# Expert part: the gathers of token rows stand one tile further ahead in GpSimd's order

## The edit

GpSimd issues four gathers, not three, ahead of its loop, and in step i of the loop the gather of tile i+4, not i+3, in front of the add of tile i. The two `e_x` buffers, the waits of each gather and add, and all other engines' programs stay as they are.

```diff
-                AHEAD = ROWS + 1
+                AHEAD = ROWS + 2
                 for i in range(AHEAD):
                     fetch(i)
                 for i in range(NST):
                     if i + AHEAD < NST:
                         fetch(i + AHEAD)
                     add(i)
```

## The computation

```python
def _L0_ffn_ref(hid, gate_w, u, g, d):          # 16 experts, TOP_K 2, INTER 112
    logits = x @ gate_w.T
    probs = jax.nn.softmax(logits.astype(jnp.float32), axis=-1)
    vals, idx = jax.lax.top_k(probs, TOP_K)
    vals = vals / jnp.sum(vals, axis=-1, keepdims=True)
...
    h = jax.nn.silu(gate_out) * up_out
    out = jnp.einsum('bei,hei,be->bh', h, d_r, w)
...
x = x + _L0_xattn_ref(_layernorm(x, axis=-1), ctx_4096, ctx_4096, itok_BxS2_0_2047, ...)
x = x + _L0_ffn_ref(_layernorm(x, axis=-1), gate_w, u, g, d)
```

## Baseline

| What | Value |
|---|---|
| median of 3 runs | 1228.25 us (1225.96 to 1229.23) |
| the profiled execution's own time | 1226.32 us |
| its span in the trace | 1224.6 us |
| TensorE busy in the span | 1072.2 us (88%) |
| GpSimd busy in the span | 567.1 us (46%) |
| DMA queue of the indirect transfers | 49.29 MB, 19.1% of 16 engines' span |
| chain that ended last, largest line | DMA of the gathers into `e_x`, 10% of the span |
| chain from 860 us on, largest line | the same DMA, 34.7% |

### Profiler output for the unedited kernel

The page is one execution under the profiler, slowest core; times in us unless marked ns, Lnnn a source line. Parts: engine busy times, 40 slices in busy tenths (PEclk is TensorE's granted clock), DMA queues, the critical chain, the costliest instruction groups (busy, mean ns, idle before and its releaser), DMA issues. The chain is left out here.

```text
span 1224.6 us, 21687 instructions
## 1 busy us (share of the span) xinstructions
PE 1072.2 (88%) x7513; PEld 886.4 (72%) x7513; DVE 707.8 (58%) x1397; ACT 530.1 (43%) x1481; POOL 567.1 (46%) x774
## 2 busy tenths in 40 slices
PE   6877799999767999999999999969459998999995
PEld 5866678888655888888888888758347776677773
DVE  5976677673366688888888888745831111111111
ACT  4310321121166777777777777605223322223221
POOL 5521344444467666666666666500233443344442
PEclk9989899999978999999999999999659999999998
DMA  7431543626675847566574742089956777777776
GB/s 267 162 104 69 189 122 114 176 87 135 174 173 134 188 111 190 146 149 170 125 181 114 190 121 88 32 330 394 300 167 135 158 159 168 164 159 166 167 170 104
DMA packets 91470, 197.45 MB, mean 161 GB/s; under 512 B 8368, under 2 KB 50352, under 8 KB 89776
## 3 DMA queue, kind: packets, MB, share of 16 engines
q1 hardware_dynamic: 77840, 146.89, 42.0%
q0 software_dynamic: 13536, 49.29, 19.1%
HBM read 132.71 MB, written 63.44 MB: 160 GB/s over the span
## 5 line engine op out<-in xcount | busy, mean ns | idle before, releaser
L900 POOL TENSOR_SCALAR a_prob<-a_prob,a_inverse 128x256 f32<-128x256 f32 x512 | 241.6, 493 | 163.9 <-DVE a_inverse L912 163.9
L858 ACT ACTIVATE a_prob<-a_s,a_neg_max 128x256 f32<-128x256 f32 x512 | 236.1, 474 | 72.7 <-DVE a_neg_max L984 71.8
L806 PE MATMUL a_t<-ident,a_prob 128*128 128x128 f32 x1024 | 139.5, 281 | 24.1 <-POOL a_prob L900 23.6
L984 DVE TENSOR_REDUCE a_neg_max<-a_s 128x4 f32<-128x1024 f32 x128 | 152.9, 1195 | 7.8 <-PE a_s L795 7.7
L1514 PE MATMUL e_g<-gu,e_x_t 128*128 x752 | 152.2, 356 | 2.2 <-ACT e_x_t L1559 2.2
L1484 POOL DMA_INDIRECT out<-e_y,kept_token x47 | 74.6, 1587 | 169.3 <-DVE e_y L1590 130.7
L1514 PEld LDWEIGHTS e_g<-gu,e_x_t 128*128 128x128 f32 x752 | 140.4, 192 | 16.5 <-issue 16.1
L806 PEld LDWEIGHTS a_t<-ident,a_prob 128*128 128x128 f32 x1024 | 117.1, 144 | 31.4 <-POOL a_prob L900 30.0
L836 PE MATMUL a_o<-a_w_hi,a_c_hi 128*128 128x512 f32 x256 | 112.0, 438 | 4.9 <-DVE a_x L932 4.2
L529 PE MATMUL q_q<-rounded,q_w_hi 128*128 128x512 f32 (+1 forms) x256 | 102.3, 399 | 2.5 <-DVE q_x_lo L565 2.5
L858 ACT ACTIVATION_READ_ACCUMULATOR a_prob<-a_s,a_neg_max 128x1 f32 x512 | 104.3, 204 | 0.0
(11 more groups left out here) (202 smaller groups left out, 1940.1 us busy)
## 6 DMA issues: line engine op xcount, KB each, us to landing
rounded<-q_scr SPq DMA_DIRECT2D x128, 256.0 KB, 5.4
gu<-gu SPq DMA_DIRECT2D x8, 1792.0 KB, 17.1
kv_raw<-ctx_t SPq DMA_DIRECT2D x16, 512.0 KB, 7.2
space<-x SPq DMA_DIRECT2D x16, 512.0 KB, 5.3
q_scr<-q_q_hi SPq DMA_DIRECT2D x32, 256.0 KB, 2.6
q_scr<-q_q_lo SPq DMA_DIRECT2D x32, 256.0 KB, 3.3
rounded<-k_scr SPq DMA_DIRECT2D x32, 256.0 KB, 8.4
a_x<-x SPq DMA_DIRECT2D x8, 1024.0 KB, 7.0
```

The costliest lines, as they stand in the source:

```text
L806: mm = pe.transpose(ps_t[:, c, r * P:(r + 1) * P], prob[:, n % RING, r, c * P:(c + 1) * P], ident[:])
L858: e = act.activation(prob[:, n % RING, r, :], ps_s[n % 2][:, r, :], ACT.Exp, bias=neg_max[:, n % RING, r:r + 1], accum_out=total[:, n % RI ...
L900: e = pool.tensor_scalar(prob[:, n % RING, r, :], prob[:, n % RING, r, :], inverse[:, n % RING, r:r + 1], 1.0, ALU.mult, ALU.mult)
L984: dve.tensor_reduce(neg_max[:, n % RING, :], ps_s[n % 2][:], AX.X, ALU.max, negate=True).then_inc(max_done, 1)
```

## A guess before measuring

The prediction took GpSimd's loop, 6.27 us a tile, to bound the expert part, and TensorE at 5.74 us after the change. Saving 0.53 us over 46 steps, 24 us, gave 1204 us, range 1197 to 1216 us.

## Measured

Run time went down by 2.4%.

| Kernel | Median us | Kernel before beside it, us | Ratio (95% interval) | Expert part in the trace, us |
|---|---|---|---|---|
| before | 1227.96 | – | 1 | 319.4 |
| with the change | 1199.03 | 1227.96 | 0.9764 (0.9747 to 0.9782) | 289.4 |

The expert part is the time from the first transposes of tile 0 to the end of the span: 905.15 to 1224.6 us before, 907.20 to 1196.6 us after. It loses 30.0 us. The 2 us by which it begins later belong to earlier stages that the change does not touch. Both medians in the table are of four launches.

What follows compares the result with a forecast made beforehand.

Steps and rivals of the forecast that it cites:

- The loop through GpSimd's order sets the pace, not TensorE: Expert part: gather, transposes, second products, copy and issues take 12.54 us for two tiles, against 11.48 us that TensorE needs.
- The change shortens the loop, and TensorE becomes the limit with over 2 us to spare: Expert part: without second products, copy and the add's issue, the loop takes 8.8 us for two tiles, under TensorE's 11.48.
- The saving of 24 us: Expert part: each tile goes from 6.27 to 5.74 us, 0.53 us less over 46 steps, 24 us.
- TensorE's idle time says the same, 21.1 us: Cross-check of the saving: TensorE idles 21.1 us before the transposes between 935 and 1200 us, without first and last tiles.
- The room also covers the steps in which an add waits for an earlier one to land: GpSimd's loop: the over 2 us to spare also covers most steps where an add waits for an earlier add's landing.
- The DMA engines' share rises to 0.86, so some stalls may stay: Expert part: DMA engines, busy 0.78 of the time at 6.3 us a tile, reach 0.86 at 5.74; stalls may remain.
- Adds that land later would make the results wait for their buffers: Strongest way to slower: closer gathers and adds delay each other, 0.2 us more a tile, 1237 us; slower given 0.05 chance.

## Afterwards

### Why the prediction was right, and where its size was off

The change made the kernel faster by 2.36% (28.9 us; ratio 0.9764, 0.9747 to 0.9782). The main cause: before, the gather of a tile's rows stood behind an accumulating transfer (the add of an earlier tile's result to the output) in GpSimd's order, so it could not start when its buffer came free, but only when that add's waits were over and the add was issued. At the median the gather started 5.1 us after the transposes that free its buffer; with the change it starts 0.27 us after them. TensorE waited 29 times and 27.6 us for gathers in the expert part; with the change it waits once, 4.2 us for the first tile, and second products follow each other every 5.73 us.

*The loop through GpSimd's order sets the pace, not TensorE* was right. With the old order kept and only the waits of adds for each other's landing taken away (odd tiles added into another tensor), the kernel still took 1218.71 us (0.9937 of the kernel before), TensorE still waited 22.2 us for gathers, and in one turn read from the trace the loop for two tiles was still 12.28 us against the 11.47 us that TensorE needs.

*The change shortens the loop, and TensorE becomes the limit with over 2 us to spare* was right. After the change TensorE was busy for 60.00 of 60.00 us. The room is larger than forecast: the gather starts 0.27 us after the transposes that free its buffer and not 1.4 us, and lands in 5.7 us and not 6.3, both at the median; with 0.87 us of transposes that makes about 6.8 us of 11.47. That room is why even a gather that also waits for the result of an earlier tile costs little: with that wait alone put back the kernel took 1202.11 us, 0.9828 of the kernel before beside it.

*The saving of 24 us* was the term that was mis-sized. The prediction took 6.27 us for a tile before, from one undisturbed turn of the loop. From the transposes of tile 2 to those of tile 46 the kernel before took 282.3 us (919.00 to 1201.31), which is 6.42 us for each of 44 steps; after, 252.3 us, 5.73 us. So the change is worth 0.68 us a tile, 30 us in all and not 24. The turn that was read had no add waiting for the landing of an earlier one; 9 turns had, and the adds of these started 10.8 us late in all. Without those waits, in the old order, 0.63% came back, about 7.7 us, which is of the size of what the prediction missed (6.42 less 6.27 us, over 44 steps 6.6 us).

*TensorE's idle time says the same, 21.1 us* was too low a measure for two reasons. It left out the first and last tiles: over the whole part the waits fell from 27.6 to 4.2 us, 23.4 us. And a stall costs more than the idle time booked for it: eight transposes that start after a wait take 1.09 us in the chain, and 0.87 us where TensorE comes from other work. For the 28 waits that went away that is about 6.2 us, and with the 23.4 us nearly the whole 30.0.

*The room also covers the steps in which an add waits for an earlier one to land* was right for the change: adds are 15.0 us late in all, but the gather of the step stands in front of such an add, the gather behind it starts at most 2.1 us after its buffer came free, and TensorE never stands. It is not so once each gather has to sit out the landing that the add of its own step waits for. With the gather in front of the add's issue but behind all its waits, the kernel took 1217.2 us, and TensorE waited 19.5 us for gathers; 31 of 44 steps kept TensorE's 5.73 to 5.79 us, and the loss lay in the steps around these landings. It waited 11.3 us for seven gathers that had sat out a landing, and 3.9 us for four that were issued right behind such a one and its add, and took 8.0 to 8.4 us to land.

*The DMA engines' share rises to 0.86, so some stalls may stay*: it rose from 0.78 to 0.84, and none stayed. *Adds that land later would make the results wait for their buffers* did not happen with the change: adds landed in 6.3 us at the median, as before, and no result waited for its buffer. It did happen with the gather behind all waits of the add: there adds started up to 8.4 us after the copy of their result (up to 3.4 us with the change) and landed in 7.2 us at the median, and VectorE waited 37.9 us for the landing of adds that held result buffers. So the way to slower that the prediction named exists, and the change stays clear of it. The clock stayed at 1.00, as forecast.

Whether these landing waits could be dropped is another matter. By the Trainium skill, "DMA: Bandwidth & Descriptors", section "Rules for kernel authors", an accumulating DMA reads its destination and writes it later, another write that lands in between is lost, and the kernel should wait for the earlier DMA's semaphore. No run here shows such a loss; in the run without the waits, neighbouring tiles added into different tensors.

### What to carry to other kernels

Where one engine issues two kinds of transfers in order, look at which of them stands in front of a transfer that something waits for: a load whose buffer is free, behind a store that waits for a result, ties two loops together that need not be tied. Read the pace of a loop from its mean over many turns and not from a clean one, as the turns with an extra wait are part of what a reordering removes. And take the name in brackets of a wait on several semaphores as a guess until the distance to each releaser has been checked.

### What the runs showed of the hardware that was not expected

In these runs a gather of 128 rows of 4 KB landed the faster, the longer ago the add in front of it was issued. By the medians of the runs it took 6.3 us when its instruction started 1.9 us after the add's, 5.7 us at 2.8 us, 5.1 us at 4.3 us, 4.8 us at 4.5 us, and 4.3 us at 4.9 us, where GpSimd's own work spaced them out. With the gather behind all waits of the add, six gathers started within 2 us of an add that itself came right behind a gather; they took 6.8 to 8.4 us. The runs differ in other things too, so that the distance is the cause is likely and not shown. The Trainium skill, "DMA: Bandwidth & Descriptors", section "Anatomy of one DMA — SWDGE (gpsimd) path", gives a transfer 2.0 us plus its bytes over 436e3, an estimate of 3.2 us for these 524,288 bytes; the shortest landing of a gather in any trace here was 4.0 us, so these gathers took longer than that.

GpSimd's multiplication on a 128x480 fp32 tile took 1.40 us or more, 1.41 us at the median, where the 493 ns of its 128x256 operation in the attention part had suggested 0.9 us.
